# Gated experts, the next layer's norm, its mask and its key/value projections in one program

### Which function is being tuned?

```python
x = x + _L1_ffn_ref(_layernorm(x, axis=-1), ...)
x = x + _L2_xattn_ref(_layernorm(x, axis=-1), ctx_1024, ctx_1024, mask_Bx1xSxS2_ik0, ...)

def _L1_ffn_ref(hidden_states, ...):      # E 32, H 256, I 128, 8 groups, TOPK 8, 2 shared
    scores = jax.nn.sigmoid(h @ gate_w.T)
    sc = scores + gate_bias
    ...                                   # 4 of 8 groups, then 8 experts; weights scores / their sum * 2.5
    g = jax.nn.silu(jnp.einsum('th,eih->tei', h, w_gate))
    u = jnp.einsum('th,eih->tei', h, w_up)
    routed = jnp.einsum('tei,ehi->th', g * u * combine[:, :, None], w_down)
    shared = jax.nn.silu(h @ sh_gate.T) * (h @ sh_up.T) @ sh_down.T
    return routed + shared

def _L2_xattn_ref(query, key, value, mask, ...):   # 16 heads of 16
    Q = split(query @ Wq.T + bq); K = split(key @ Wk.T + bk); V = split(value @ Wv.T + bv)
    scores = Q K^T / sqrt(16)
    scores = jnp.where(mask == 0, -1e9, scores)
    return softmax(scores) V @ Wo.T + bo
```

### What does the change do?

The gated stage and the masked attention stage become one. A new block, `gated_phase`, routes chunk by chunk: the norm, the turning, the logits and the routing of chunk 0 come first, those of chunk c + 1 are placed behind units of chunk c. The key and value projections of layer 2 come before the first unit, while chunk 0 is routed. Behind later units come layer 2's norm of chunk c - 1 and the mask's rows of chunk c; the last chunk's norm follows the last unit. The units are laid out one by one, without a loop and without emptying between chunks; the shared experts come first in each chunk, and the routing weights have 3 buffers for 4. The attention block has a new way, `keyed`: it projects queries alone, 2 items before the first scores and 6 behind them.

```diff
-def heads_attend_phase(nc, k, w, o, layer, rope, masked):
+def heads_attend_phase(nc, k, w, o, layer, rope, masked, keyed=False):
...
-        ITEMS = 6
-        FIRST = 2 * ITEMS
+        ITEMS = KD if keyed else 6
+        FIRST = ITEMS if keyed else 2 * ITEMS
         EVERY = LEAD // (B * ITEMS - FIRST)
...
             b, i = divmod(p, ITEMS)
+            if keyed:
+                return "q", i, b, p
...
+        def load_keys(eng, b, g):
+            if not keyed:
+                for i in range(2):
+                    eng.wait_ge(stored[i], 16 * 2 * (b + 1))
+            load_stack(eng, Ks, k.kparts, ((0, 0, 2), (2, 0, 1)), k_loaded, b, g)
+        def load_queries(eng, b, g):
+            for i in range(2):
+                if keyed:
+                    s = b * ITEMS + i
+                    eng.wait_ge(stored[s % SLOTS], 16 * 2 * (s // SLOTS + 1))
+                else:
+                    eng.wait_ge(stored[2 + i], 16 * 2 * (b + 1))
+            load_stack(eng, Qs, k.qparts, ((0, 0, 1), (1, 0, 2)), q_loaded, b, g)
...
-                for g in range(NG):
-                    load_stacks(sp, 0, g)
-                    store(SLOTS + 2 * g)
-                    store(SLOTS + 2 * g + 1)
-                place_maxima(0)
-                for s in range(3 * SLOTS, 4 * SLOTS):
-                    store(s)
+                if keyed:
+                    sp.dma_start(w.bv[:], w.bv_src).then_inc(bv_loaded, 16)
+                    sp.wait_ge(ones_set, 1)
+                    for g in range(2):
+                        load_keys(sp, 0, g)
+                    store(0)
+                    store(1)
+                    for g in range(2, NG):
+                        load_keys(sp, 0, g)
+                    for g in range(NG - 1):
+                        load_queries(sp, 0, g)
...
+                    pool.wait_ge(bv_loaded, 16)
+                    for g in range(NG):
+                        copy_values(g)
+                    for s in range(ITEMS, 2 * ITEMS):
+                        low(s)
+                else:
...
+def gated_phase(nc, k, io, w, mask):
...
+    NE = SHARED + E32
+    NU = B * NE
+    NW, NHID, NCB = 4, 3, 3
+    WID = 2 * KD * P + D
+    T2 = 2 * P
+    KI = [("key", b, m) for b in range(B) for m in range(KD)]
+    VI = [("value", b, m) for b in range(B) for m in range(TPB // 2)]
+    TURN, LOGITS, ROUTE, COMB, CUT, LAST = (4, 5), 8, 9, 20, 24, (27, 28)
+    ROWS, MASK = (12, 15, 18, 21), (30, 31, 32, 33)
+    def behind(c, e):
+        items = []
+        if c + 1 < B:
+            if e in TURN:
+                items.append(("turn", c + 1, TURN.index(e)))
+            if e == LOGITS:
+                items.append(("logits", c + 1, 0))
+            if e == COMB:
+                items.append(("comb", c + 1, 0))
+        if c and e in LAST:
+            items.append(("last", c - 1, LAST.index(e)))
+        if e in MASK:
+            items.append(("mask", c, MASK.index(e)))
+        return items
+    first_items = [("turn", 0, 0), ("turn", 0, 1), ("logits", 0, 0)] + KI + [("comb", 0, 0)] + VI
...
+        Wk = Pair(parted(W.high[:, 2, 0:KD * D]), parted(W.low[:, 2, 0:KD * D]))
+        Wv = Pair(parted(W.high[:, 3, 0:KD * D]), parted(W.low[:, 3, 0:KD * D]))
+        cuts = ((parted(raw[:, 2, 0:KD * D]), Wk), (parted(raw[:, 3, 0:KD * D]), Wv), (parted(comb[:, NCB - 1, :]), w.W["Wq"][:]))
...
+                def load_matrices(u):
+                    if u >= NW:
+                        sp.wait_ge(w_split, u - NW + 1)
+                    elif u >= 2:
+                        sp.wait_ge(kv_split, u)
+                    sp.dma_start(raw[:, u % NW], io["w_gated"][u % NE]).then_inc(w_loaded[u % NW], 16)
+                def store_weights(b):
+                    freed(sp, ("comb", b, 0))
+                    sp.dma_start(k.comb[:, b * S:(b + 1) * S], combT).then_inc(comb_stored, 16)
+                def load_weights(u):
+                    c, e = divmod(u, NE)
+                    if e < SHARED:
+                        return
+                    q = c * E32 + e - SHARED
+                    if q >= NCB:
+                        sp.wait_ge(full_done, unit_of_routed(q - NCB) + 1)
+                    elif q == NCB - 1:
+                        sp.wait_ge(kv_split, 4)
+                    if e == SHARED:
+                        sp.wait_ge(comb_stored, 16 * (c + 1))
+                    sp.dma_start(comb[:, q % NCB, :], k.comb[e - SHARED:e - SHARED + 1, c * S:(c + 1) * S].to_broadcast([P, S])
+                                 ).then_inc(comb_loaded[q % NCB], 16)
+                sp.dma_start(gate_raw[:], io["L1_ffn_gate_w"].rearrange("(c p) e -> p c e", p=P)).then_inc(gate_loaded, 16)
...
+                for u in range(2, NU):
+                    c, e = divmod(u, NE)
+                    if e - 2 in ROWS:
+                        t = c * TPB + ROWS.index(e - 2)
+                        if t:
+                            sp.wait_ge(pen_ready, t)
+                        rows = slice(t % TPB * P, (t % TPB + 1) * P)
+                        sp.dma_start(mask[:], io["mask_Bx1xSxS2_ik0"][c, 0, rows, :]).then_inc(mask_loaded, 16)
+                    if e == COMB + 5 and c + 1 < B:
+                        store_weights(c + 1)
+                    load_matrices(u)
+                    load_weights(u)
+                for i in range(NHID):
+                    sp.wait_ge(k_stored[i], 32 * len(range(i, len(KI), NHID)))
...
+                def turn_mask(item):
+                    _, b, kt = item
+                    pe.wait_ge(pen_ready, (b + 1) * TPB)
+                    to = SD[:, slot(item), :].bitcast(BF16)
+                    for qt in range(TPB):
+                        mm = nc.tensor.transpose(to[:, qt * P:(qt + 1) * P], k.pen[:, b * TPB + qt, kt * P:(kt + 1) * P], k.identb[:])
+                    mm.then_inc(side_ready, 1)
...
+                def up(u):
+                    c, e = divmod(u, NE)
+                    wg, wu, _ = matrices(u)
+                    pe.wait_ge(w_split, u + 1)
+                    if u >= 2:
+                        pe.wait_ge(prod_done, u - 1)
+                    if e == 0:
+                        for h in range(2):
+                            freed(pe, ("turn", c, h))
+                    for m, ps in ((wg, G), (wu, U)):
+                        for kd in range(KD):
+                            mm = product(nc, ps[:, u % 2, :], m[:, kd, :], k.xnT[:, kd, c * S:(c + 1) * S], kd == 0, kd == KD - 1)
+                    mm.then_inc(gu_ready, 1)
+                def down(u):
+                    c, e = divmod(u, NE)
+                    wd = matrices(u)[2]
+                    pe.wait_ge(hid_done, u + 1)
+                    for i in range(TPB):
+                        if e == 0 and c and i % 2 == 0:
+                            pe.wait_ge(y_added, (c - 1) * TPB + i + 2)
+                        mm = product(nc, Y[:, i // 2, i % 2, :], hid[:, u % NHID, i * P:(i + 1) * P], wd,
+                                     e == 0 and i % 2 == 0, e == NE - 1)
+                    mm.then_inc(down_done, 1)
+                for item in first_items:
+                    side(item)
+                for u in range(NU):
+                    up(u)
+                    for item in behind(*divmod(u, NE)):
+                        side(item)
+                    if u >= 2:
+                        down(u - 2)
+                down(NU - 2)
+                down(NU - 1)
+                for item in last_items:
+                    side(item)
...
+                def matrices_high(u):
+                    act.wait_ge(w_loaded[u % NW], 16 * (u // NW + 1))
+                    if u >= NW:
+                        act.wait_ge(down_done, u - NW + 1)
+                    elif u >= 2:
+                        ready(act, (KI if u == 2 else VI)[-1])
+                    nc.scalar.copy(W.high[:, u % NW], raw[:, u % NW]).then_inc(w_high, 1)
...
+                def keys(item):
+                    _, b, m = item
+                    i, s = KI.index(item), at[item] % 2
+                    ready(act, item)
+                    if i == 0:
+                        act.wait_ge(small_loaded, 16 * 3)
+                    if i >= 2:
+                        act.wait_ge(k_low, i - 1)
+                    nc.scalar.activation(full[:, i % 2, :], SD[:, s, :], ACT.Identity, bias=bk[:, m:m + 1]).then_inc(side_free[s], 1)
+                    freed(act, item)
+                    if i >= NHID:
+                        act.wait_ge(k_stored[i % NHID], 32 * (i // NHID))
+                    nc.scalar.copy(hid.high[:, i % NHID, :], full[:, i % 2, :]).then_inc(k_high, 1)
...
+                act.wait_ge(kv_loaded, 16 * 3)
+                for from_, pair in cuts:
+                    nc.scalar.copy(pair.high, from_).then_inc(kv_high, 1)
+                for n, item in enumerate(first_items):
+                    if n == 5:
+                        matrices_high(0)
+                        matrices_high(1)
```

(228 more changed lines are left out.)

471 lines of the change are left out of this document (239 added, 232 removed).

### What did one profiled run look like?

How to read it: one execution, slowest core, us unless ns; L and a number is a source line. 1 busy time by engine, 2 the same in 40 slices (tenths; PEclk the granted TensorE clock), 3 DMA queues, 4 the chain that set the end, 5 groups by cost and what they waited for, 6 DMA issues and landing times. The chain is left out here.

```text
span 2793.7 us, 40516 instructions
## 1 busy us (share of the span) xinstructions
PE 2197.0 (79%) x13682; PEld 1650.1 (59%) x13682; DVE 1741.5 (62%) x3729; ACT 1190.9 (43%) x1685; POOL 590.1 (21%) x553
## 2 busy tenths in 40 slices
PE   5898729975998729999999977999727919719992
PEld 4433429974533428888888864333517917519992
DVE  4696438875798366667676763775435746717663
ACT  3476316642376324444444443665314503214440
POOL 4110333334111210000000013000252253151114
PEclk7899859997899869999999978999858959859996
DMA  4442037633432015454554425221015331043213
GB/s 143 144 107 63 17 99 242 224 113 117 120 76 54 6 32 162 145 150 145 150 162 135 154 96 173 59 58 28 5 54 187 124 76 44 19 167 122 98 53 100
DMA packets 187492, 295.02 MB, mean 106 GB/s; under 512 B 24848, under 2 KB 105129, under 8 KB 187360
## 3 DMA queue, kind: packets, MB, share of 16 engines
q1 hardware_dynamic: 179680, 274.85, 32.5%
q0 software_dynamic: 7680, 18.52, 2.4%
HBM read 238.47 MB, written 55.31 MB: 105 GB/s over the span
## 5 line engine op out<-in xcount | busy, mean ns | idle before, releaser
L814 ACT ACTIVATE att_probs<-att_ST 128x1024 f32<-128x1024 f32 x384 | 378.3, 1023 | 203.5 <-PE att_ST L675 99.8
L775 DVE TENSOR_REDUCE att_M<-att_SA 128x1 f32<-128x512 f32 x512 | 318.8, 683 | 78.1 <-PE att_SA L660 75.8
L660 PE MATMUL att_SA<-att_Ks,att_Qs 48*128 48x512 f32 x768 | 277.0, 511 | 21.8 <-DMA att_Qs<-qparts 9.4
L81 PE MATMUL experts_Y<-matrices_W_high,experts_hT_high 128*128 128x256 f32 x768 | 227.5, 296 | 1.8 <-DVE experts_hT_low L76 1.8
L675 PE MATMUL att_ST<-att_Qs,att_Ks 50*128 50x512 f32 x768 | 186.6, 463 | 49.3 <-DMA att_Qs<-att_mT 23.0
L660 PEld LDWEIGHTS att_SA<-att_Ks,att_Qs 48*128 48x128 f32 x768 | 112.8, 193 | 185.2 <-DVE att_M L775 111.2
L83 PE MATMUL experts_Y<-matrices_W_high,experts_hT_low 128*128 128x256 f32 x768 | 215.2, 280 | 0.0
L82 PE MATMUL experts_Y<-matrices_W_low,experts_hT_high 128*128 128x256 f32 x768 | 215.1, 280 | 0.0
L712 PE MATMUL att_O<-att_probs,att_Vg 128*32 128x512 f32 x1536 | 211.1, 622 | 1.6 <-ACT att_probs L814 1.6
L76 POOL TENSOR_TENSOR matrices_W_low<-matrices_raw,matrices_W_high 128x2048 fp32r<-128x2048 f32 x29 | 133.8, 4614 | 366.6 <-ACT matrices_W_high L1764 366.6
L771 DVE CUSTOM_DVE_ANT_0 heads_spread<-att_SA,heads_pen 128x512 bf16<-128x512 f32 x256 | 162.0, 687 | 75.5 <-PE att_SA L660 61.8
(11 more groups left out here) (367 smaller groups left out, 6011.3 us busy)
## 6 DMA issues: line engine op xcount, KB each, us to landing
experts_raw<-in_w_gated SPq DMA_DIRECT2D x136, 384.0 KB, 4.2
matrices_raw<-in_L_ffn_w SPq DMA_DIRECT2D x32, 1024.0 KB, 6.1
experts_comb<-comb SPq DMA_DIRECT2D x128, 256.0 KB, 3.7
matrices_raw<-in_L_ffn_W SPq DMA_DIRECT2D x16, 1024.0 KB, 6.8
kparts<-att_probs SPq DMA_DIRECT2D x48, 256.0 KB
qparts<-att_probs SPq DMA_DIRECT2D x48, 256.0 KB
att_Ks<-kparts SPq DMA_DIRECT2D x96, 128.0 KB, 2.9
att_Qs<-qparts SPq DMA_DIRECT2D x96, 128.0 KB, 3.4
```

What stands on the lines that cost most here:

```text
L81: nc.tensor.matmul(out, lhsT.high, rhs.high, start=start, stop=False, skip_group_check=True)
L660: nc.tensor.matmul(SA[:, slot, :], Qs[rows, g, j2, qt * P:(qt + 1) * P], Ks[rows, g, j2, :], start=True, stop=True).then_inc(sa_ready, 1)
L775: ins = nc.vector.tensor_reduce(M[:, G % 2, c:c + 1], SA[:, at % RING, :], AX.X, ALU.max)
L814: nc.scalar.activation(probs[:, kt % 2, j2], ST[:, j2], ACT.Exp).then_inc(exp_done, 1)
```

### How long did it take before?

| | |
|---|---|
| median of 3 runs | 2798.23 us (2795.88 to 2806.87) |
| profiled execution | 2795.5 us, span 2793.7 us |
| TensorE (PE) busy | 2197.0 us, 79% |
| VectorE (DVE) busy | 1741.5 us, 62% |
| ScalarE (ACT) busy | 1190.9 us, 43% |
| GpSimd (POOL) busy | 590.1 us, 21% |
| granted TensorE clock, mean | 0.879 |

### Did it help?

Change in run time: -1.3%.

The changed kernel takes 2761.14 us (median of 4 runs, 2756.78 to 2763.86) where the kernel before takes 2797.06 us (median of 4). The ratio is 0.9874, with a 95% interval of 0.9855 to 0.9894: faster by 1.3%, about 36 us. The profiled execution of the changed kernel took 2756.78 us.

The account below looks back on a forecast made before the run. TensorE was taken to bound the units, at 4.18 us each. Terms of -26, -12, +32, -29 and -3 us sum to -38, giving 2760 us, between 2741 and 2784; faster by over 0.5% with a chance of 0.89.

Parts of the forecast that it names:

- The start: Norm and routing before the first unit: only chunk 0 turned and routed, projections beside it; 42 us for 68, -26.
- The units: The 136 expert units: -12 us for filling and emptying, +22 for moved work on TensorE, +10 for late engines.
- The way to the first scores: Last expert matmul to layer 2's first scores: last norm 10 us, query projection through DRAM 18; 28 for 57.5, -29.
- The scores up to the turned ones: Layer 2's scores behind the first ones: paced by VectorE as before, fewer projections among them; about -3 us.
- The strongest way to the other side: Units: three weight buffers and VectorE's side work delay loads; 4.5 us a unit for 4.18, +43 us, about 2803 us.

### Why was the prediction right, and where its steps were off?

**The main cause.** The kernel is 36 us faster because the routing and norm of three chunks, the next norm and the mask no longer stand in front of TensorE but run behind its units, and because the units no longer empty between chunks. Adding the parts one by one showed it: units in a straight line alone took 2784.66 us for 2798.94 of the kernel before in the same set of runs; with norm and routing by chunk as well, 2756.21 us; with the next norm and the mask behind the units too, and the projections' weights loaded ahead of them, 2739.38 us. The last step of the change, the key and value projections moved ahead of the first unit, gives some 20 us of that back and leaves the 2761.14 us (for 2797.06 of the kernel before in its own set).

**The total and the direction held.** The forecast of 2760 us stands beside 2761.14, but as a sum of four terms whose errors cancel: three gains fell 5 to 8 us short of the forecast, and one cost came out 18 us smaller. That the total fits so closely is luck.

- *The start* (norm, turning and routing up to the first unit) was forecast at 42 us, a gain of 26. It took 51.3 for 69.7, a gain of 18.4. The step that failed is that the projections would run beside chunk 0's routing. With keys and values put back into attention the start took 29.0 us, and TensorE there waited only 10.98 us for the routing weights. The projections are longer than that wait: TensorE was busy for 36.3 us of the start with them and for 8.4 without. The routing weights' turn on TensorE came 34.4 us after the start with them, and 28.1 without; VectorE had the weights ready after 30.9 us, so 3.6 of these 6.3 us are the keys' share holding TensorE. The values' share, 14 us, stands whole between these weights and the first unit.
- *The units* were forecast at 20 us more (12 less for emptying, 22 more for side work, 10 for engines that come late). They took 2.4 us more. This was the worst of the terms. The side work was sized well: it took 19.0 us over the straight units, for 22 (the forecast's own figures, 48 transposes of the norm's kind, 64 of the mask's and 5 us of logits, add up to 24). But straightening gave 16.6 us for 12, and nothing came late: TensorE waited 0.4 us in 590. The 10 us were a guess beside a reading that said the opposite, VectorE busy for 397 of 586 us before; with its new work it is busy for 448 of 590 and still has room.
- *The way to the first scores* was forecast at 28 us and took 33.3 for 57.5. The last norm took the 10 us that I gave it (from 1620.1 to the first query projection at 1630.5); the queries' projection and way through DRAM took 22.7 us instead of 18, a figure for which the forecast named no reading. With one group's queries moved ahead of the other groups' keys in the DMA queue it took 29.0 us, so the order of the queue is most of what I missed.
- *The scores up to the turned ones* were forecast to be 3 us shorter, paced by VectorE. They took 38.8 us for 36.6, though 6 projections stand among them for 12. VectorE does not pace them: it is busy for 22.8 of the 38.8 us, and was for 23.4 of 36.6 before. TensorE is busy for 35 of them, mostly at the lower of its two levels: granted clock 0.56 here, 0.87 before. With 70 unused matmuls issued in the wait ahead, the clock was 0.73 and the stretch 35.3 us. The Trainium skill, TensorE: Matmul & The Clock Gate, Part 1, says that the throttled state is the default and that activity releases it, with levels of 1.2 and 2.4 GHz. The runs agree with it in direction (0.73 for 0.56 with the added matmuls) and no more: with the same matmuls as here, but the query loads moved forward in the queue, the clock was 0.51 and the stretch 39.8 us. Nor does the clock explain all of the length: in four kernels with 12 projections ahead of the scores and 12 among them it lay between 0.77 and 0.87, and the stretch took 36.6 to 37.5 us at either.

**The strongest way to the other side** was a unit of 4.5 us, from three buffers for the routing weights instead of four and a late VectorE. It did not happen. Units without side work still take 4.18 us, and one with a piece of the mask's turning 4.46 to 4.47; TensorE's waits in the whole stretch are 0.4 us, so what is added is that piece's own matmuls.

**Why moving the keys and values lost time.** With them in the attention block, 12 projections ran before the first scores and TensorE was busy for 21.68 us of 33.1; with two query projections alone it was busy for 7.51 us of 33.1. The first scores wait for the first queries to be stored to DRAM and loaded back in either case, and the old place of the projections was inside that wait. The move took them from a wait that stayed (33.4 us to the first scores without the move, 33.3 with it) and put them on the path to the first unit: 22.3 us at the start and 1.8 us behind the first scores, where the clock is lower (0.56 for 0.77), less 2.1 us in the units, 1.5 us in the rest of attention and 0.1 us before the first scores. These make 20.3 us in the profiled executions; the two ratios, 0.9791 and 0.9874 of before, say 23 us. A part of the wait could have been had: with the queries' stores and loads ahead of the other groups' keys the first scores came after 29.0 us, 4.3 us sooner, which is far less than the 22.3 us lost at the start.

What stays open: the shares of the mask, of the next norm and of the earlier loading of the projections' weights, which were only moved together (23.4 us off the way to the first scores, 7.7 us onto the units), and why the clock did not stay at its upper level behind the added matmuls.

### What carries over to other kernels?

Behind a stretch that one engine bounds, side work of that engine costs its own time and, if the others have room, nothing more; what it frees is the serial chain that it made elsewhere: norm and routing of three chunks took 41.6 us off the start for 13.4 us more of units. Before work is moved into an idle stretch, hold its length on that engine against the wait that is really there (here 28 us of projections on TensorE against a wait of 11 us), and ask whether the wait that it leaves will get any shorter. Here the wait for the trip through DRAM did not, until the order of the queue was changed too, and the projections hidden in it had cost next to nothing there.

### What did the hardware show that I had not expected?

Fewer matmuls can leave a stretch no shorter: with 6 projections among 36 score matmuls it took 38.8 us at a granted clock of 0.56, and with 12 it took 36.6 us at 0.87 before and 37.0 us at 0.77 with the keys and values put back. With 70 unused matmuls in the wait ahead, the 6 projections' stretch took 35.3 us at 0.73, so a part of the difference is the clock's. With the queries put ahead of the other groups' keys, four query stores of 256 KB, the last issued at 1645.42 us, let the load that needs them start only at 1651.46 us, 6.0 us later. In the changed kernel eight key loads stand in between, which the queue issued until 1647.15 us, and 8.4 us passed (1639.76 to 1648.18). The Trainium skill, DMA: Bandwidth & Descriptors, section "Anatomy of one DMA", gives a fixed cost of about 2.0 us for a transfer issued by GpSimd and puts most of it in the confirmation of the write. The stores here go by the SyncE queue, four behind each other, and the trace shows their wait as a whole and not its parts: the 6.0 us are about three times that fixed cost, and for this kernel the measurement decides.
